# Fused attention kernel: the down product shares the gate's bank and tangent

### What does this kernel compute?

```python
def fp4_linear(x, w):
    xq = fp4_quant_dequant(x)
    wq = fp4_quant_dequant(w)
    return jnp.einsum('bsk,nk->bsn', xq, wq)
gate = fp4_linear(x, w_gate)      # 128 -> 352
y = fp4_linear(x, w_up)           # 128 -> 352
h = jax.nn.silu(gate) * y
return fp4_linear(h, w_down)      # 352 -> 128
...
xn = _layernorm(x, axis=-1)
s = _L0_attn_ref(xn, ...)         # causal softmax attention, 8 heads, two maps each
g = _silu(_L0_ffn_ref(xn, ...))
x = x + s * g
```

### Which lines change?

Down of tile i no longer goes into ps_f two steps after the transposes. It is issued right ahead of the gate of tile i + 2, into the columns of the gate's bank behind the 352 of the gate. One tanh over 480 columns then serves both, and DVE makes the product of down between the two products of the gate. So that both need the same factor in front of the tanh, the weights of down are halved when they are kept, and the later factor 0.25 becomes 0.5. The last two tiles of the last iteration stay as they were. The copy of the transposed hidden values moves in DVE's order and waits for the down that reads the tile before.

```diff
-                        ins = nc.vector.tensor_copy(m.down_w[0:r, i * P:(i + 1) * P], ps_of[2][0:r, i * P:(i + 1) * P])
+                        ins = nc.vector.tensor_scalar(m.down_w[0:r, i * P:(i + 1) * P], ps_of[2][0:r, i * P:(i + 1) * P],
+                                                      0.5, None, ALU.mult)
...
+        def down_alone(it, i):
+            return isinstance(it, int) and it == ITER - 1 and i >= GT - 2
+        def down_with(it, i):
+            return not (isinstance(it, int) and it == 0 and i < 2)
...
                 if (i := at_tile(n, GATE, 0)) is not None:
                     act.wait_ge(gate_made, 4 * it + i + 1)
-                    nc.scalar.activation(th, buffer("gate", i)[:, 0:INNER], ACT.Tanh, scale=0.5).then_inc(th_made, 1)
+                    width = INNER + P if down_with(it, i) else INNER
+                    nc.scalar.activation(th[:, 0:width], buffer("gate", i)[:, 0:width], ACT.Tanh, scale=0.5).then_inc(th_made, 1)
...
-                if (i := at_tile(n, DOWN + 1, 0)) is not None:
+                if (i := at_tile(n, DOWN + 1, 0)) is not None and down_alone(it, i):
                     act.wait_ge(down_made, 4 * it + i + 1)
-                    nc.scalar.activation(ty, ps_f[:, 0:P], ACT.Tanh, scale=0.25).then_inc(ty_made, 1)
+                    nc.scalar.activation(ty, ps_f[:, 0:P], ACT.Tanh, scale=0.5).then_inc(ty_made, 1)
...
+                    if down_with(it, i):
+                        nc.vector.scalar_tensor_tensor(out=m.g0[:, ds(it * GN + (i - 2) * P, P)], in0=th[:, INNER:INNER + P],
+                                                       scalar=1.0, in1=buffer("gate", i)[:, INNER:INNER + P],
+                                                       op0=ALU.add, op1=ALU.mult)
...
-                if (i := at_tile(n, HIDDEN, 3)) is not None:
+                if (i := at_tile(n, HIDDEN + 1, 1)) is not None:
                     dve.wait_ge(h_turned, 4 * it + i + 1)
+                    once(dve, down_made, 4 * it + i)
                     nc.vector.tensor_copy(hq_t[:, 0:2 * P], ps_f[:, 0:2 * P])
...
             def gate(it, i):
                 pe.wait_ge(xt_kept, it + 1)
                 wait_free(it, "gate", i)
+                if down_with(it, i):
+                    down(4 * it + i - 2, buffer("gate", i)[:, INNER:INNER + P])
                 nc.tensor.matmul(buffer("gate", i)[:, 0:INNER], xq_t[:, i * P:(i + 1) * P], m.gu_w[:, 0:INNER], start=True,
                                  stop=True).then_inc(gate_made, 1)
...
             def turn_hidden(it, i):
                 pe.wait_ge(hq_made, 4 * it + i + 1)
-                once(pe, g_made, 4 * it + i)
+                if down_alone(it, i) and i == GT - 1:
+                    pe.wait_ge(g_made, 1)
+                else:
+                    once(pe, h_kept, 4 * it + i)
...
-                if (i := at_tile(n, DOWN, 3)) is not None:
-                    down(it, i)
+                if (i := at_tile(n, DOWN, 3)) is not None and down_alone(it, i):
+                    down(4 * it + i, ps_f[:, 0:P])
...
-            nc.vector.scalar_tensor_tensor(out=prod, in0=ps_f, scalar=0.25, in1=batch(m.g0, u), op0=ALU.mult,
+            nc.vector.scalar_tensor_tensor(out=prod, in0=ps_f, scalar=0.5, in1=batch(m.g0, u), op0=ALU.mult,
```

More of the change, by code:

```diff
@@ L641, in attention_phase @@
         x_buf = [sb(f"xq_{n}", GN // BLK) for n in ("amax", "scale", "inverse")] + [sb("xq_power", GN)]
-        th, h, hq = sb("gate_tanh", INNER), sb("hidden", INNER), sb("hq", INNER)
+        th, h, hq = sb("gate_down_tanh", INNER + P), sb("hidden", INNER), sb("hq", INNER)
         h_buf = [sb(f"hq_{n}", INNER // BLK) for n in ("amax", "scale", "inverse")] + [sb("hq_power", INNER)]
@@ L827, in place @@
                     act.wait_ge(gate_made, 4 * it + i + 1)
-                    nc.scalar.activation(th, buffer("gate", i)[:, 0:INNER], ACT.Tanh, scale=0.5).then_inc(th_made, 1)
+                    width = INNER + P if down_with(it, i) else INNER
+                    nc.scalar.activation(th[:, 0:width], buffer("gate", i)[:, 0:width], ACT.Tanh, scale=0.5).then_inc(th_made, 1)
                 if k < STEPS and tick in (1, 3):
                     exp(it, k, tick // 2)
-                if (i := at_tile(n, DOWN + 1, 0)) is not None:
+                if (i := at_tile(n, DOWN + 1, 0)) is not None and down_alone(it, i):
                     act.wait_ge(down_made, 4 * it + i + 1)
-                    nc.scalar.activation(ty, ps_f[:, 0:P], ACT.Tanh, scale=0.25).then_inc(ty_made, 1)
-                    if isinstance(it, int) and it == ITER - 1 and i >= GT - 2:
-                        first_heads_dev(i - (GT - 2))
+                    nc.scalar.activation(ty, ps_f[:, 0:P], ACT.Tanh, scale=0.5).then_inc(ty_made, 1)
+                    first_heads_dev(i - (GT - 2))
             run(act, place)
@@ L872, in place @@
                     dve.wait_ge(th_made, 4 * it + i + 1)
-                    nc.vector.scalar_tensor_tensor(out=h, in0=th, scalar=1.0, in1=buffer("gate", i)[:, 0:INNER], op0=ALU.add,
-                                                   op1=ALU.mult).then_inc(u_made, 1)
+                    nc.vector.scalar_tensor_tensor(out=h, in0=th[:, 0:INNER], scalar=1.0, in1=buffer("gate", i)[:, 0:INNER],
+                                                   op0=ALU.add, op1=ALU.mult).then_inc(u_made, 1)
+                    if down_with(it, i):
+                        nc.vector.scalar_tensor_tensor(out=m.g0[:, ds(it * GN + (i - 2) * P, P)], in0=th[:, INNER:INNER + P],
+                                                       scalar=1.0, in1=buffer("gate", i)[:, INNER:INNER + P],
+                                                       op0=ALU.add, op1=ALU.mult)
                 if (i := at_tile(n, GATE, 3)) is not None:
@@ L885, in place @@
                             ins.then_inc(hq_made, 1)
-                if (i := at_tile(n, HIDDEN, 3)) is not None:
+                if (i := at_tile(n, HIDDEN + 1, 1)) is not None:
                     dve.wait_ge(h_turned, 4 * it + i + 1)
+                    once(dve, down_made, 4 * it + i)
                     nc.vector.tensor_copy(hq_t[:, 0:2 * P], ps_f[:, 0:2 * P])
                     nc.vector.tensor_copy(hq_t[0:96, 2 * P:3 * P], ps_f[0:96, 2 * P:3 * P]).then_inc(h_kept, 1)
-                if (i := at_tile(n, DOWN + 1, 2)) is not None:
-                    dve.wait_ge(ty_made, 4 * it + i + 1)
+                if (i := at_tile(n, DOWN + 1, 2)) is not None and down_alone(it, i):
+                    dve.wait_ge(ty_made, i - (GT - 2) + 1)
                     nc.vector.scalar_tensor_tensor(out=m.g0[:, ds(it * GN + i * P, P)], in0=ty, scalar=1.0, in1=ps_f[:, 0:P],
@@ L1000, in turn_hidden, with down @@
                 ins.then_inc(h_turned, 1)
-            def down(it, i):
-                pe.wait_ge(h_kept, 4 * it + i + 1)
+            def down(tile, dst):
+                pe.wait_ge(h_kept, tile + 1)
                 for c, (s, r) in enumerate(ICH):
-                    ins = nc.tensor.matmul(ps_f[:, 0:P], hq_t[0:r, c * P:(c + 1) * P], m.down_w[0:r, c * P:(c + 1) * P],
+                    ins = nc.tensor.matmul(dst, hq_t[0:r, c * P:(c + 1) * P], m.down_w[0:r, c * P:(c + 1) * P],
                                            start=c == 0, stop=c == 2)
@@ L1189, in first_stat @@
                 cols = slice(h * T // 2, (h + 1) * T // 2)
-                nc.vector.scalar_tensor_tensor(out=prod[:, cols], in0=ps_f[:, cols], scalar=0.25, in1=m.g0[:, cols],
+                nc.vector.scalar_tensor_tensor(out=prod[:, cols], in0=ps_f[:, cols], scalar=0.5, in1=m.g0[:, cols],
                                                op0=ALU.mult, op1=ALU.mult).then_inc(half_gated if h == 0 else gated, 1)
```

### What does the profiler show before the change?

How to read it: one execution, slowest core, us unless ns; L and a number is a source line. 1 busy time by engine, 2 the same in 40 slices (tenths; PEclk the granted TensorE clock), 3 DMA queues, 4 the chain that set the end, 5 groups by cost and what they waited for, 6 DMA issues and landing times. The chain is left out here.

```text
span 741.6 us, 15925 instructions
## 1 busy us (share of the span) xinstructions
PE 603.0 (81%) x4811; PEld 369.1 (50%) x4812; DVE 522.2 (70%) x1444; ACT 494.2 (67%) x844; POOL 329.6 (44%) x479
## 2 busy tenths in 40 slices
PE   7677856999999999999999978876684777888870
PEld 5455542333333333333333347765473676877870
DVE  4989776879797988888887779863663433434475
ACT  2388776999999999999999952441333444655651
POOL 0334344445453434444444444254645354554561
PEclk8799897999999999999999998997985799999995
DMA  7000001006556555656666005111202122222285
GB/s 188 30 15 28 30 1 58 1 2 107 100 96 103 93 100 94 92 82 102 107 107 109 2 1 198 44 41 59 75 30 65 40 73 58 78 70 68 73 251 156
DMA packets 76267, 56.06 MB, mean 76 GB/s; under 512 B 6529, under 2 KB 70849, under 8 KB 75969
## 3 DMA queue, kind: packets, MB, share of 16 engines
q1 hardware_dynamic: 70688, 46.01, 29.9%
q0 software_dynamic: 4352, 8.99, 3.6%
q10 hardware_dynamic: 1184, 0.56, 0.3%
HBM read 15.36 MB, written 28.65 MB: 59 GB/s over the span
## 5 line engine op out<-in xcount | busy, mean ns | idle before, releaser
L814 ACT ACTIVATE attend_prob<-attend_ring 128x1024 f32<-128x1024 f32 (+1 forms) x320 | 273.4, 967 | 20.2 <-PE attend_ring L960 19.8
L758 POOL TENSOR_SCALAR_AFFINE_SELECT attend_prob<-attend_prob 128x256 f32<-128x256 f32 x256 | 122.9, 505 | 132.1 <-ACT attend_prob L814 128.1
L980 PE MATMUL attend_ps_o<-attend_prob,attend_v_slot 128*32 128x512 f32 (+3 forms) x1536 | 157.5, 498 | 0.0
L1932 POOL DMA_INDIRECT expert_outputs<-routed_linear_gated,routed_expert_goal_now x72 | 70.2, 975 | 71.1 <-DVE routed_linear_gated L1976 58.2
L1059 POOL DMA_INDIRECT slots<-rows,slot_index x64 | 62.4, 975 | 64.5 <-issue 38.6
L960 PE MATMUL attend_ring<-attend_qk_slot 32*128 32x512 f16 (+3 forms) x672 | 74.0, 329 | 10.1 <-ACT attend_prob L814 8.3
L960 PEld LDWEIGHTS attend_ring<-attend_qk_slot 32*128 32x128 f16 x672 | 22.2, 91 | 97.4 <-ACT attend_prob L814 38.4
L1953 DVE TENSOR_TENSOR outed_linear_head_normed<-outed_linear_head_normed,routed_linear_ps_c 128x256 f32<-128x256 f32 x72 | 30.1, 419 | 42.0 <-ACT outed_linear_head_normed L2046 30.2
L2046 ACT ACTIVATE outed_linear_head_normed<-routed_linear_ps_c 128x256 f32<-128x256 f32 x72 | 27.5, 382 | 45.5 <-PE routed_linear_ps_c L2093 30.8
L2093 PE MATMUL routed_linear_ps_c<-outed_linear_head_normed,head_turned 128*128 128x128 f32 x384 | 53.9, 286 | 4.2 <-ACT outed_linear_head_normed L2022 3.1
L980 PEld LDWEIGHTS attend_ps_o<-attend_prob,attend_v_slot 128*32 128x32 f32 x1536 | 33.7, 108 | 45.3 <-issue 37.7
(11 more groups left out here) (294 smaller groups left out, 1303.0 us busy)
## 6 DMA issues: line engine op xcount, KB each, us to landing
slots<-attend_zeros SPq DMA_DIRECT2D x24, 715.0 KB, 10.7
attend_qk_slot<-qk_parts SPq DMA_DIRECT2D x14, 512.0 KB, 3.1
x_pairs<-slots SPq DMA_DIRECT2D x72, 65.0 KB
v_all<-expert_outputs SPq DMA_DIRECT2D x8, 512.0 KB, 4.3
xn_all<-project_xn SPq DMA_DIRECT2D x8, 256.0 KB, 2.3
w<-w_laid SPq DMA_DIRECT2D x1, 2048.0 KB, 7.7
rows<-rows SPq DMA_DIRECT2D x4, 512.0 KB
out<-xn_all SPq DMA_DIRECT2D x8, 256.0 KB, 3.7
```

Of the source, the lines that this page charges most:

```text
L758: ins = nc.gpsimd.affine_select(out=edge, in_=edge, compare_op=ALU.is_ge, fill=0.0, base=0, pattern=[[0, 2], [1, P]], channel_multiplier=-1)
L814: nc.scalar.activation(probs(k, pair)[:, :, 0:width], scores[:, :, 0:width], ACT.Exp, scale=HD ** -0.5).then_inc(exp_made[u][pair], 1)
L980: ins = nc.tensor.matmul(ps_o[RB * s:RB * (s + 1), off:QC], v4[slot][:, j, s], probs(k, s // 2)[:, s % 2, at:at + cols], start=j == 0, sto ...
L1932: pool.indirect_dma_start(m.outputs, bass.IndirectOffsetOnAxis(goal_now[i][:, j:j + 1], 0), y_out[i][:, j * P:(j + 1) * P], None).then_inc ...
```

### What were the times without the change?

| what | us |
|---|---|
| median of 3 runs | 744.39 |
| the profiled execution's own time | 743.29 |
| span of its profile | 741.6 |
| busy: TensorE (PE) | 603.0 |
| busy: VectorE (DVE) | 522.2 |
| busy: ScalarE (ACT) | 494.2 |
| busy: GpSimd (POOL) | 329.6 |

### What happened to the run time?

Slower: a run takes 1.4% more time than it did.

The changed kernel takes 752.10 us (median of 10 runs, 746.46 to 754.66), the kernel before 743.28 us (median of 10 runs, 734.39 to 746.61). The ratio is 1.0144, with a 95% interval from 1.0099 to 1.0189: slower, by 8.8 us between the medians.

A forecast was written before the change was run, and what follows sets the result against it. ScalarE and TensorE were taken as both nearly full in the attention stage. -(0.29 + 0.17 + 0.17) + 0.75 = about +0.12 us a tile, +3.6 us over 30 tiles, taken as +2.6: 747 us, range 738 to 754.

The forecast's parts named there:

- Down has no slack ahead of the gate: TensorE's burst before each gate: with down added, the gate's tangent and next exponential come 0.75 to 0.86 us later.
- The term of 0.75 us: Cost per merged tile in the attention stage: delay of the gate's tangent and next exponential by down, taken as 0.75 us.
- What goes away: ScalarE, attention stage: down's separate tangent 0.29 us, its wait 0.17 us, perhaps 0.17 us of scores' wait saved a tile.
- The wider tangent hides behind the wait for scores: ScalarE behind the gate: the joint tangent's 128 extra columns, 0.12 us by slope, hide in the wait for scores.
- The sum, 0.75 - 0.63 = +0.12 us a tile: Attention stage: savings against down's delay give about +0.12 us a tile, +3.6 us over 30 merged tiles.
- The product of down on DVE ahead of the one with up: DVE: down's 0.28 us product precedes the product with up, whose end frees the gate's buffer; part lost again there.
- the absorbed part: Attention stage: part of TensorE's burst absorbed where units are narrow; with the loss at the buffer, +3.6 became +2.6 us.
- The strongest way to the other side: TensorE absorbs down while waiting: 0.28 us a tile, 8.4 us gained, 736 us; chance of over 0.5% faster 0.27.

### Why the prediction had the direction right and the size wrong

The forecast was 747 us, slower by 2.6 us than the 744.39 us known then; measured were 752.10 us against 743.28 us, slower by 8.8 us, inside the range of 738 to 754 us. The main cause of the outcome is the place of the down products in TensorE's order. Put right ahead of the gate, on which ScalarE waits next, they cost 2.47 us in an iteration of the attention stage, which holds four tiles (40.37 us with them, 37.90 us without). In their old place, two steps behind the transposes of the tile's hidden values, they cost 1.32 us (39.50 and 38.18 us). The 1.15 us between is more than the 0.28 us that all the rest of the change gains.

- **Down has no slack ahead of the gate: right.** The prediction said that gate was done just as its tangent began, so that with down ahead of it the tangent and the next exponential would come 0.75 to 0.86 us later. The gate's tangent, which waited for TensorE at one of 32 gates before, waits 0.47 to 0.82 us at each gate, 2.55 us in four tiles, 0.64 us on average. TensorE runs values, transposes, down and gate there with no idle time between them. Without the down products these waits are gone, and 0.62 us a tile comes back. The term of 0.75 us was somewhat too large. It came from a down product with scores behind it, 0.86 us from start to start; ahead of the gate it is 0.67 to 0.70 us.
- **What goes away, 0.29 us of the tangent of down, 0.17 us of its wait and 0.17 us of the scores' wait around it, 0.63 us a tile: the term that was mis-sized.** Taking down and its tangent out of the old place is worth 0.33 + 0.07 = 0.40 us, each measured with the other left in. The 0.29 us is the tangent's record from start to end. ScalarE's instructions overlap: with the scores at hand the next exponential started 0.15 us after the tangent did (166.27 and 166.42 us). Where they were not at hand, the tangent ran while ScalarE would have waited for TensorE anyway. With the tangent alone left out of the kernel before, the waits of 0.34 and 0.49 us and the tangent's 0.28 us became one wait of 1.10 us, and the iteration went from 39.50 only to 39.22 us, 0.07 us a tile. The Trainium skill says of this, in Perfetto Trace Analysis, "Optimizing Scalar/DVE Operations", that profiled latency holds about twice the data-access overhead for which the engine is busy, as the other half overlaps with the next instruction. Its figure of about 51 ns for ScalarE on PSUM, with 128 elements at the 0.833 ns each of the Trainium skill's page ScalarE: Activation LUTs, "What ACT_TABLE_LOAD costs", makes 0.16 us by estimate; the trace agrees with 0.15 us. With the overhead doubled the record would be 0.21 us by estimate, and there the trace differs, with 0.28 us.
- **The wider tangent hides behind the wait for scores: right.** It takes 0.571 us where the gate's own took 0.464 us with nothing overlapping, and behind it the exponential still waits 0.35 us for scores. Split again into two tangents the kernel takes 752.72 us, and an iteration is 0.13 to 0.19 us longer than with one.
- **The sum, 0.75 - 0.63 = +0.12 us a tile: right in sign, too small.** Both terms were too large, the saving by 0.23 us and the cost by 0.13 us, so the two errors partly cancelled. The sum is 0.62 - 0.40 = 0.22 us, and 30 tiles make 6.5 us, which is what the attention stage grew by in the two traces (319.3 to 325.8 us). The prediction then cut 3.6 to 2.6 us, as part of the burst would be absorbed where the exponentials are narrow (512 columns for 1024). That went the wrong way: at the gates behind narrow exponentials the waits are the longest, 0.82 and 0.79 us.
- **The product of down on DVE ahead of the one with up: no effect.** The prediction set it against the absorbed part without a price. With this product left out of the changed kernel the iteration is 40.37 us, unchanged.
- **The strongest way to the other side, TensorE absorbing down in a wait it already has: did not happen ahead of the gate.** It happens in part in the old place, where down takes 0.77 to 0.86 us from start to start and costs 0.33 us a tile. Within 3 us of a down product TensorE sat idle there for an exponential (down started at 204.53 us, and the scores of 207.04 us had waited 0.36 us). At the gate the tangent is next in ScalarE's order and TensorE has no idle time. That this is why the prices differ fits the rows, but was not tested by itself.
- **What was seen only later:** the burst is not the same limit at each gate. In the changed kernel the gate's buffer was free before down began (at the gate of 198.10 us by 0.31 us), so TensorE's own order held up the gate. With the three transposes of hidden moved from ahead of the gate to behind that step's values, two gates of four came earlier (wait 0.18 for 0.47 us). But one still waited 0.82 us, as its down product now sat idle 0.25 us until an exponential released the buffer. Part of the time won was spent at later scores (0.70 for 0.39 us), and the kernel took 751.82 us, an iteration 40.20 for 40.37 us.

Of the 8.8 us between the medians, 6.5 us is accounted for in this way. One execution of each kernel was traced, and those two differ by 6.1 us. Executions of one and the same kernel spread over 8 to 12 us, and whether the other 2.3 us is more than that spread stays open. The granted clock of TensorE has no part in the 6.5 us: it is 0.66 on average over the first 15 us of the stage in both traces and 1.00 over the rest of it.

### What carries over to other kernels?

These are readings of one kernel. Where an engine feeds another through a ring of a few buffers, the price of an instruction can depend on where it stands (0.33 or 0.62 us a tile here): price it by the wait of the consumer at that point, not by its duration or by the engine's total, and be wary of putting it right ahead of the product that the consumer takes next. Merging two short instructions on the consumer saved no more than their start-to-start distance here, and nothing where the consumer would have waited anyway. Before adding up savings, look whether the waits around the removed instruction are for the same producer, since then they flow together rather than vanish (0.34 + 0.28 + 0.49 us became 1.10 us).

### What did the runs show of the hardware that was not expected?

- ScalarE: a 128-column tangent on PSUM with a record of 0.31 us let the next exponential start 0.15 us after its own start; alone it was recorded with 0.28 us.
- TensorE: six matrix instructions that take 0.7 us from start to start (196.61 to 197.31 us) cost the stage 0.62 us a tile ahead of the gate and 0.33 us in their old place, at the same granted clock of 1.00.
- The 10 exponentials between two gates run in one piece in three of four tiles after the change (9.27, 7.57 and 9.27 us), so that the added waits sit at the gates alone.
